# The second graph layer's product from fp16 parts instead of fp32

**Trace summary.** One profiled execution on the slowest core, in us unless ns is written; L12 is line 12 of the kernel. 1 busy time (PEld: TensorE's weight loads), 2 busy tenths in 40 slices (PEclk: granted clock), 3 DMA queues, 4 the chain that ended last, 5 costly groups with the idle time before them and its releaser, 6 DMA issues.

```text
span 1740.0 us, 39318 instructions
## 1 busy us (share of the span) xinstructions
PE 1518.0 (87%) x12680; PEld 1118.0 (64%) x12680; DVE 1314.4 (76%) x4298; ACT 1138.6 (65%) x3268; POOL 421.9 (24%) x312
## 2 busy tenths in 40 slices
PE   4999999999999982035899999999999999999996
PEld 3788788878888861023666666666666666666662
DVE  3899989999999976853667676767777777767665
ACT  2777877787878761007677676776777677767641
POOL 1121112111111200123332324242423233332400
PEclk9999999999999985557999999999999999999999
DMA  2112211221222114010111101011111111110000
GB/s 79 50 61 84 66 60 61 84 66 60 72 72 66 50 50 161 2 58 25 31 44 31 47 30 42 30 42 34 38 36 36 36 36 39 34 48 24 25 13 19
DMA packets 85561, 84.64 MB, mean 49 GB/s; under 512 B 6552, under 2 KB 84408, under 8 KB 85256
## 3 DMA queue, kind: packets, MB, share of 16 engines
q1 hardware_dynamic: 85224, 83.24, 15.2%
q0 software_dynamic: 288, 0.79, 0.1%
HBM read 58.28 MB, written 25.72 MB: 48 GB/s over the span
## 4 chain that ended last, share of the span: by engine, by line
PE 40%; ACT 7%; DVE 4%; issue 1%; POOL 0%; DVEq 0%; POOLq 0%
PE big L952 17%; PE work L783 9%; PE big L783 7%; PE turn L974 3%; ACT probs L681 3%; DVE acc L1460 2%; ACT probs L758 2%; ACT relu L748 1%; PE turn L1082 1%; PE big L777 1%; PE turn L777 1%; DVE probs L1552 1%; ACT wide L742 1%; PE big L1029 0%; PE work L964 0%
## 5 line engine op out<-in xcount | busy, mean ns | idle before, releaser
L1460 DVE SCALAR_TENSOR_TENSOR acc<-big,coef_low,acc 128x256 f32<-128x256 f32 x512 | 246.9, 482 | 116.5 <-PE big L952 106.2
L610 ACT ACTIVATE probs<-masked,negmax 128x256 f32<-128x256 f32 x512 | 253.7, 510 | 30.7 <-DVE negmax L1174 30.6
L498 POOL TENSOR_TENSOR rstd<-var,minus_half 128x2 f32<-128x2 f32 x96 | 68.8, 716 | 652.9 <-DVE var L1128 652.8
L1174 DVE CUSTOM_DVE_ANT_0 masked<-big,mask_nm 128x256 f32<-128x256 f32 x512 | 186.4, 420 | 30.3 <-issue 11.6
L1137 DVE SCALAR_TENSOR_TENSOR probsT_lo<-turn,probsT_hi 128x512 f16<-128x512 f32 x256 | 164.4, 684 | 17.5 <-ACT probsT_hi L600 17.0
L952 PE MATMUL big<-ew_hi,z_hi 128*128 128x512 f16 x512 | 152.6, 380 | 25.6 <-DVE acc L1460 25.5
L564 POOL TENSOR_TENSOR masked<-wide,mask_ds 128x512 f32<-128x512 f32 x32 | 40.8, 1274 | 496.8 <-ACT wide L742 496.8
L587 POOL TENSOR_TENSOR wide_masked<-wide,mask_ds 128x1024 f32<-128x1024 f32 x64 | 149.5, 2359 | 19.8 <-ACT wide L754 11.7
L600 ACT ACTIVATE probsT_hi<-turn 128x512 f16<-128x512 f32 x256 | 139.8, 603 | 20.7 <-PE turn L826 20.7
L952 PE MATMUL big<-ew_lo,z_hi 128*128 128x512 f16 x512 | 152.3, 379 | 0.0
L952 PE MATMUL big<-ew_hi,z_lo 128*128 128x512 f16 x512 | 152.2, 379 | 0.0
(11 more groups left out here) (257 smaller groups left out, 3606.8 us busy)
## 6 DMA issues: line engine op xcount, KB each, us to landing
x_in<-in_x_dram SPq DMA_DIRECT2D x32, 256.0 KB, 2.7
adj_in<-in_adj_dram SPq DMA_DIRECT2D x32, 256.0 KB, 3.0
x_keep<-in_x_dram SPq DMA_DIRECT2D x32, 256.0 KB, 2.8
x_dram<-x SPq DMA_DIRECT2D x32, 256.0 KB, 2.2
z_dram<-z SPq DMA_DIRECT2D x32, 256.0 KB, 2.2
z<-z_dram SPq DMA_DIRECT2D x32, 256.0 KB, 2.7
adj_in<-in_adj_t_dram SPq DMA_DIRECT2D x32, 256.0 KB, 2.7
x_keep<-x_dram SPq DMA_DIRECT2D x32, 256.0 KB, 2.9
```

What stands on the lines that cost most here:

```text
L610: ins = nc.scalar.activation(probs[u % 2][:, k, :], masked[u % 2][:, k, :], ACT.Exp, bias=negmax[g][:, u, k:k + 1], scale=-1.0, accum_out= ...
L1174: ins = nc.vector.tensor_tensor_reduce(masked[u % 2][:, k, :], big4(0 if u == 0 else 1)[:, k, :], mask_nm[g][:, k % 2, :], -1.0, -2 * MASK ...
L1460: ins = nc.vector.scalar_tensor_tensor(out=acc[cg][:, t, :], in0=bank[to][:, b * D:b * D + D], scalar=coef_low[cg][:, t, 2 * two + b:2 * t ...
```

**Old kernel.**

- time, median of 3 runs: 1740.97 us (1740.53 to 1741.61)
- profiled execution: time, span: 1741.8 us, 1740.0 us
- busy: TensorE (PE), VectorE (DVE), ScalarE (ACT), GpSimd (POOL): 87%, 76%, 65%, 24%
- mean granted clock of TensorE: 0.948
- chain that ended last, by engine: PE 40%, ACT 7%, DVE 4%

**Task.**

```python
def gat_layer(x, mask, W, a_src, a_dst, bias, concat):
    xl = (x @ W).reshape(B, N, H, F)
    asrc = jnp.einsum('bnhf,hf->bnh', xl, a_src)
    adst = jnp.einsum('bnhf,hf->bnh', xl, a_dst)
    e = jax.nn.leaky_relu(asrc[:, :, None, :] + adst[:, None, :, :], 0.2)
    e = jnp.where(mask[..., None], e, -1e9)
    attn = jax.nn.softmax(e, axis=1)
    out = jnp.einsum('bsdh,bshf->bdhf', attn, xl)
    ...
h = jax.nn.elu(gat_layer(x, mask, W1, att_src1, att_dst1, b1, concat=True))   # 512 features
h = gat_layer(h, mask, W2, att_src2, att_dst2, b2, concat=False)              # the product here: 512 -> 256
```

**Modification.**

`h` and the weights `W2` (with their two attention columns) are split into a high and a low fp16 part, scaled by 64. ScalarE makes the high part of each half of `hT`, VectorE the low part by a subtraction; TensorE sums three fp16 products (24 matmuls of 258 columns for a graph) and waits for the low parts. The copies out of PSUM undo the scale. `hT` has one buffer instead of two. In VectorE's order, `add_expert` of unit 6 (the seventh) stands between the two subtractions. The parts of `W2` are made once, in the setup between the loops.

```diff
+        w2_hi, w2_lo = (sb(s, [P, KF, D + 2], F16) for s in ("w2_hi", "w2_lo"))
-        hT = pair("hT", [P, KF, N])
+        hT = sb("hT", [P, KF, N])
+        hT_hi, hT_lo = (sb(s, [P, KF, N], F16) for s in ("hT_hi", "hT_lo"))
...
+                def keep_h(a):
+                    act.wait_ge(h_ready.sem, h_ready.now(i, 2 * g + a + 1))
+                    nc.scalar.activation(hT_hi[:, 2 * a:2 * a + 2, :], hT[:, 2 * a:2 * a + 2, :], ACT.Copy, scale=SPLIT)\
+                        .then_inc(hT_hi_ready.sem, 1)
...
                 if has(0):
                     hexps(1)
+                    keep_h(0)
+                    keep_h(1)
...
                     nc.scalar.activation(adst_steep2[g][:, :], big[0][:, :, D + 1], ACT.Identity,
-                                         bias=steep_shift[:, :], scale=STEEP)
-                    nc.scalar.copy(xl2[g][:, :, :], big[0][:, :, 0:D + 2]).then_inc(xl2_kept.sem, 1)
+                                         bias=steep_shift[:, :], scale=STEEP / SPLIT ** 2)
+                    nc.scalar.activation(xl2[g][:, :, :], big[0][:, :, 0:D + 2], ACT.Copy, scale=1 / SPLIT ** 2)\
+                        .then_inc(xl2_kept.sem, 1)
...
-                    pe.wait_ge(h_ready.sem, h_ready.now(i, 2 * g + 2))
+                    pe.wait_ge(hT_lo_ready.sem, hT_lo_ready.now(i, 2 * g + 2))
                     for t in range(NT):
-                        ins = product(big[0][:, t, 0:D + 2], lambda c: hT[g][:, c, t * P:t * P + P],
-                                      lambda c: w2_sb[:, c, :], KF)
+                        n = 0
+                        for hp, wp in ((hT_hi, w2_hi), (hT_hi, w2_lo), (hT_lo, w2_hi)):
+                            for c in range(KF):
+                                ins = nc.tensor.matmul(big[0][:, t, 0:D + 2], hp[:, c, t * P:t * P + P], wp[:, c, :],
+                                                       start=(n == 0), stop=(n == 3 * KF - 1))
+                                n += 1
                     ins.then_inc(xl2_made.sem, 1)
...
-                for full, hi, lo in ((mw_sb, mw_hi, mw_lo), (watt, watt_hi, watt_lo), (w1_sb, w1_hi, w1_lo)):
+                for full, hi, lo in ((mw_sb, mw_hi, mw_lo), (watt, watt_hi, watt_lo), (w1_sb, w1_hi, w1_lo),
+                                     (w2_sb, w2_hi, w2_lo)):
                     parts(full, hi, lo)
...
                 def elu(a):
+                    if a == 0 and has(-1):
+                        v.wait_ge(xl2_made.sem, xl2_made.now(p, q + 1))
                     v.wait_ge(hexp_done.sem, hexp_done.now(i, 2 * g + a + 1))
...
+                def low_h(a):
+                    v.wait_ge(hT_hi_ready.sem, hT_hi_ready.now(i, 2 * g + a + 1))
+                    low_part(hT_lo[:, 2 * a:2 * a + 2, :].rearrange("p c n -> p (c n)"),
+                             hT[:, 2 * a:2 * a + 2, :].rearrange("p c n -> p (c n)"),
+                             hT_hi[:, 2 * a:2 * a + 2, :].rearrange("p c n -> p (c n)"), SPLIT)\
+                        .then_inc(hT_lo_ready.sem, 1)
...
                 if has(0):
                     elu(1)
+                    low_h(0)
                 if has(-2):
                     add_expert(i - 1, g, 6, 1, 8, 8)
+                if has(0):
+                    low_h(1)
                 if has(-1):
                     v.wait_ge(logits_made.sem, logits_made.now(p, q + 1))
```

More of the change, by code:

```diff
@@ L331, in bass_gnn_ffn_stack @@
             "xl_made", "xl_kept", "gat_made", "hexp_done", "h_ready"))
+        hT_hi_ready, hT_lo_ready = event("hT_hi_ready", 4), event("hT_lo_ready", 4)
         xl2_made, xl2_kept, wide2_made, wide2_kept, masked2_ready, relu2_done, negmax2_ready, exps2_done = (
@@ L1468, in elu @@
                 def elu(a):
+                    if a == 0 and has(-1):
+                        v.wait_ge(xl2_made.sem, xl2_made.now(p, q + 1))
                     v.wait_ge(hexp_done.sem, hexp_done.now(i, 2 * g + a + 1))
-                    nc.vector.scalar_tensor_tensor(out=hT[g][:, 2 * a:2 * a + 2, :].rearrange("p c n -> p (c n)"),
+                    nc.vector.scalar_tensor_tensor(out=hT[:, 2 * a:2 * a + 2, :].rearrange("p c n -> p (c n)"),
                                                    in0=hexp[a][:, :], scalar=1.0, in1=work[a][:, :],
                                                    op0=ALU.min, op1=ALU.max).then_inc(h_ready.sem, 1)
+                def low_h(a):
[4 more added lines that the diff above has]
+                        .then_inc(hT_lo_ready.sem, 1)
                 def keep_xl(t):
```

**Effect.** Slower: a run takes 4.3% more time than it did.

The changed kernel takes 1817.2 us (median of 4 runs, 1812.97 to 1818.08) against 1740.75 us before: a ratio of 1.0434, 95% interval 1.0415 to 1.0452, or 76 us slower.

What follows compares the result with a forecast made beforehand. TensorE was taken to bound the second loop, running without a break. A 2.1 us wait less 1.0 gained is 1.1 us a graph, 35 for 32 graphs, plus one or two for setup: 1741 + 37 = 1778 us, range 1762 to 1794.

Steps and rivals of the forecast that it cites:

- The direction: Whole kernel: slower by over 0.2% at 0.89, within 0.2% at 0.04, faster by over 0.2% at 0.07.
- The wait: Second loop, ahead of the product: TensorE stands 2.1 us a graph until low_h(1), ready at about 1354.0 against 1351.90.
- lead to make up the time: VectorE, second loop: a 2 us lead each frame would remove the wait, giving 1709 us; the prediction said none exists.
- The shorter product: TensorE, second loop: 24 f16 matmuls at 0.108 us, 2.6 us against 3.6 for fp32, gaining 1.0 us a graph.
- The split of the weights between the loops: Setup: splitting the weights adds one or two us.
- The rivals: Experiments, second loop: fp16 product slow by itself, or added VectorE and ScalarE work lengthening the frame; no chance given.

**Why the prediction was wrong.**

The prediction was slower, at 1778 us with a range of 1762 to 1794; the kernel took 1817.2. The direction held, and the size was off by a factor of two: 76 us against 37.

**The main cause.** TensorE, which had run the second loop almost without a wait, idles 2.11 us in each frame (one graph's turn of that loop) until VectorE has the low parts of `h`, and in 23 of 29 frames its granted clock then falls to 0.5 in the product behind. With TensorE given useless matmuls during that wait and nothing else altered, the clock stayed at 1.00 and the kernel took 1783.1 us: 34 us of the loss are the clock. The other 42 us, between 1740.8 and 1783.1, are in the main the wait less the shorter product, and the setup. Without the fall, then, the time is within the stated range, five us above the 1778.

**The wait: right.** The prediction had 2.1 us from the vector instructions between the second half of the ELU (which makes `hT`) and the product; the trace shows 2.11. VectorE had no lead to make up the time, as the prediction said. With the second subtraction put ahead of the addition the wait was 1.38 us and the kernel took 1763.4 us, 54 us less than the changed one.

**The shorter product: right at the full clock, wrong where the clock fell.** The prediction reckoned 24 matmuls of 258 columns at 0.108 us, 2.6 us in all against 3.6, a gain of 1.0. This is the step that failed: the rate was read where TensorE had worked without a break, and was carried over to a product that stands behind a new wait. At a granted clock of 1.00 the 24 take 2.70 us, a gain of 0.90; in a frame with the fall 4.33, which is a loss of 0.7. Four matmuls, start to start, went from 0.45 us to 0.86. The Trainium skill, in "TensorE: Matmul & The Clock Gate", section "Wait — 56ns, not 53.3ns?", states that matmuls of N columns start N cycles of 1.2 GHz apart at the low clock, and N cycles of 2.4 GHz and about 2.5 ns apart at the full one; an estimate from it is 215 and 110 ns for 258 columns, and the trace agrees with its 0.215 and 0.112 us.

**What the prediction left out.** It priced the wait as idle time alone, and the product at the clock of the trace before, 1.00 in all of that loop's frames from 845 us on; for a fall of the clock the sum had no term. A wait on the busiest engine can cost twice: 2.11 us of idle time, and some 1.5 us in the product where the clock fell. The Trainium skill, in the section "HAM oscillation — how this bites in real kernels" of "TensorE: Matmul & The Clock Gate", describes a loop that waits some 3 to 5 us for a DMA in each turn and so begins each turn at the low clock; here the trace shows it in 23 of 29 frames, behind a shorter wait, 2.11 us, and one for VectorE.

**The sum as measured.** A frame took 28.32 us before, on average. With 2.11 for the wait and 0.90 gained it would be 29.53, and the frames at a full clock show 29.57. The fall adds about 1.55 in 23 of 29: 29 x 1.25 + 23 x 1.55 = 72 us, and the 29 frames took 892.97 us against 821.24, 71.7 more. The split of the weights between the loops adds 1.9 us (0.70 and 1.23 for its two instructions). The 2 to 3 us that are left of the 76 lie at the loop's ends and ahead of it, and are not told apart.

**The rivals.** The added work on VectorE and ScalarE is the cost only where TensorE waits for it: with TensorE waiting for the high parts alone, the low part left out of the product, all the added work still done and `hT` still in one buffer, the kernel took 1737.3 us, a ratio of 0.9985 to the one before (0.9975 to 0.9994). TensorE then waits 0.66 us a frame, for ScalarE's second copy. Nor is the fp16 product the cost: with the fp32 product put back behind the same wait the kernel took 1821.5 us. In that run the clock fell in 7 of 29 frames only, every fifth for most of the loop, where the changed kernel kept it in every fourth. Which frames lose the clock behind an equal wait stays open; the runs show that they do, not what picks them.

**What to carry to other kernels.**

Where one engine sets the pace, follow the whole chain of a split operand to it: a shorter product is lost if its parts arrive late, here 0.90 us gained against 2.11 waited, behind two subtractions with an unrelated addition between them. The place of that addition alone was worth 54 us (1763.4 us with it behind), and even so the kernel was slower than the 1740.8 before. Price a new wait of TensorE in two terms, the idle time and what follows at half the clock, and read the granted clock of single stages in the trace after, since a mean of 0.926 against 0.948 hides it. To tell the two terms apart, fill the wait with matmuls that nobody reads: what the kernel gains by it is the clock's.

**What the runs showed of the hardware.**

A wait of 2.11 us was enough for the granted clock to fall at the product behind it, in 23 of 29 frames with the fp16 product and in 7 of 29 with the fp32 one. With the second subtraction ahead of the addition, behind waits of 1.38 us the clock fell in none of 28 frames, but behind waits of 1.45 us it fell in two of three. With a wait of 0.66 us it fell in none. The length of the wait alone does not decide: the loop's first product waited 2.45 us, in the changed kernel too, and kept its clock. The fall can come in the last part of the wait or up to 1.3 us into the product. Here it comes some 0.2 us before the product that begins at 1337.13 in the changed kernel (columns as in the busy table by stretch, the fifth number is the granted clock):

```profile
1334.90:1336.90 2.00, 0.12 (x5) 1.00 0.42 115
1336.95:1337.13 0.18, 0.00 (x1) 0.50 0.31 108
```

So nearly all of the wait reads 1.00, and it is the matmuls behind it that are slow. It costs 1.3 to 1.7 us each time, with either product; once, behind the fp32 one, 3.0.
